# Two stages change places in a transformer layer, and a float32 copy of the normalised input goes

### Which function is being tuned?

```python
x = x + attn(layernorm(x))        # x: 16 x 2048 x 1024
x = x + ffn(layernorm(x))

def attn(x):
    delta = sigmoid(x @ W_t.T + b_t) * 0.99 + 0.01
    Bu = x @ W_b.T + b_b                        # 16 values
    h = scan(exp(A * delta), Bu)                # h_t = a_t h_(t-1) + Bu_t
    y = h @ W_c.T + b_c + x * D
    return y @ W_o.T + b_o

def ffn(x):
    h = bitlinear(x, w_fc) + gate * (x @ v.T @ fast_b.T @ u.T)   # 4096 wide
    r = maximum(h, 0)
    return bitlinear(r * r, w_proj)
```

### What was edited?

In the main loop, `emit_front2(i + 2)` moves behind `emit_back2(i + 1)`. In `emit_front1b` the three passes over the tile (multiply into `xn32`, subtract in place, copy to bfloat16 `xnb`) become four rounds of two chunks: multiply into `tmp2`, subtract straight into `xnb`. `xn32` no longer holds the normalised input, so `emit_back1` multiplies by D from the bfloat16 `xnb`. The wait for the output store moves to the place where `xn32` is now first written. Three waits guard `tmp2`.

```diff
     def emit_front1b(j, rs):
-        def _mults(ve, j=j, rs=rs):
-            wait(ve, "vector", "s_S", rs)
-            if j >= 2:
-                wait(ve, "vector", "s_out%d" % (j % 2), 16 * ((j - 2) // 2 + 1))
-            ve.tensor_tensor(out=qA, in0=mA, in1=rstdA, op=ALU.mult)
-            for dc in range(DCH):
-                last = ve.tensor_tensor(out=xn32[:, p, dc], in0=src[:, dc],
-                                        in1=rstdA, op=ALU.mult)
...
-            for dc in range(DCH):
-                last = ve.tensor_tensor(out=xn32[:, p, dc], in0=xn32[:, p, dc],
-                                        in1=qA, op=ALU.subtract)
...
-            inc(ve.tensor_copy(out=xnb[:, p], in_=xn32[:, p]), "s_V")
+        for pp in range(DCH // 2):
+            def _m1(ve, j=j, pp=pp, rs=rs, first=first, prev_s1=prev_s1):
+                if first:
+                    wait(ve, "vector", "s_S", rs)
+                    wait(ve, "vector", "s_V", run["tmp2"])
+                    ve.tensor_tensor(out=qA, in0=mA, in1=rstdA, op=ALU.mult)
+                else:
+                    wait(ve, "vector", "s_V", prev_s1)
+                ve.tensor_tensor(out=tmp2[:, 0], in0=src[:, 2 * pp],
+                                 in1=rstdA, op=ALU.mult)
+                inc(ve.tensor_tensor(out=tmp2[:, 1], in0=src[:, 2 * pp + 1],
+                                     in1=rstdA, op=ALU.mult), "s_V")
...
+                wait(ve, "vector", "s_V", md)
+                ve.tensor_tensor(out=xnb[:, p, 2 * pp], in0=tmp2[:, 0], in1=qA,
+                                 op=ALU.subtract)
+                inc(ve.tensor_tensor(out=xnb[:, p, 2 * pp + 1], in0=tmp2[:, 1],
+                                     in1=qA, op=ALU.subtract), "s_V")
...
     def emit_back1(j):
-                ve.tensor_scalar(out=tmp2[:, 0], in0=xn32[:, p, 2 * pp],
+                else:
+                    wait(ve, "vector", "s_V", run["tmp2"])
+                ve.tensor_scalar(out=tmp2[:, 0], in0=xnb[:, p, 2 * pp],
...
-                inc(ve.tensor_scalar(out=tmp2[:, 1], in0=xn32[:, p, 2 * pp + 1],
+                inc(ve.tensor_scalar(out=tmp2[:, 1], in0=xnb[:, p, 2 * pp + 1],
...
         def _wo_stt(ve, j=j):
+            if j >= 2:
+                wait(ve, "vector", "s_out%d" % (j % 2), 16 * ((j - 2) // 2 + 1))
...
     def emit_back2(j, sq2_done):
...
                     wait(ve, "vector", "s_S", rs)
+                    wait(ve, "vector", "s_V", run["tmp2"])
...
         if i + 2 < nt:
             emit_front1b(i + 2, rs1)
-            emit_front2(i + 2)
         if i + 1 < nt:
             emit_back2(i + 1, s2)
+        if i + 2 < nt:
+            emit_front2(i + 2)
```

More of the change, by code:

```diff
@@ L523, in build_nc @@
     ffa_last = {}
-    run = {"statsv1": 0, "wo_stt": 0, "final": 0, "yb": 0}
+    run = {"statsv1": 0, "wo_stt": 0, "final": 0, "yb": 0, "tmp2": 0}
     def emit_front1(j):
@@ L599, in emit_front1b @@
         src = x_s[:, p]
-        def _mults(ve, j=j, rs=rs):
-            wait(ve, "vector", "s_S", rs)
-            if j >= 2:
-                wait(ve, "vector", "s_out%d" % (j % 2), 16 * ((j - 2) // 2 + 1))
-            ve.tensor_tensor(out=qA, in0=mA, in1=rstdA, op=ALU.mult)
-            last = None
-            for dc in range(DCH):
-                last = ve.tensor_tensor(out=xn32[:, p, dc], in0=src[:, dc],
-                                        in1=rstdA, op=ALU.mult)
-            inc(last, "s_V")
@@ L627, in emit_front1b, with _s1 @@
-        blk.vector(_xnbcast)
-        ln1c_done[j] = ctr["s_V"]
+        first = True
+        prev_s1 = 0
+        for pp in range(DCH // 2):
[10 more added lines that the diff above has]
+                                     in1=rstdA, op=ALU.mult), "s_V")
+            blk.vector(_m1)
+            md = ctr["s_V"]
+            def _s1(ve, j=j, pp=pp, md=md):
+                wait(ve, "vector", "s_V", md)
[3 more added lines that the diff above has]
+                                     in1=qA, op=ALU.subtract), "s_V")
+            blk.vector(_s1)
+            prev_s1 = ctr["s_V"]
+            first = False
@@ L630, in emit_front2 @@
+        ln1c_done[j] = run["tmp2"] = ctr["s_V"]
     def emit_front2(j):
@@ L745, in emit_back1 @@
             prev_ybp = ctr["s_V"]
-        yb_done[j] = run["yb"] = ctr["s_V"]
+        yb_done[j] = run["yb"] = run["tmp2"] = ctr["s_V"]
         wod = {}
@@ L870, in emit_back2 @@
             first = False
-        ln2_done[j] = ctr["s_V"]
+        ln2_done[j] = run["tmp2"] = ctr["s_V"]
     def emit_ffnA(i):
```

### What does the profiler show before the change?

One profiled execution on the slowest core, in us unless ns is written; L12 is line 12 of the kernel. 1 busy time (PEld: TensorE's weight loads), 2 busy tenths in 40 slices (PEclk: granted clock), 3 DMA queues, 4 the chain that ended last, 5 costly groups with the idle time before them and its releaser, 6 DMA issues.

```text
span 2183.5 us, 14875 instructions; the slowest of 8 cores (2169.4 to 2183.5 us)
## 1 busy us (share of the span) xinstructions
PE 1364.4 (62%) x5768; PEld 614.7 (28%) x5768; DVE 920.1 (42%) x933; ACT 333.1 (15%) x392; POOL 26.9 (1%) x42
## 2 busy tenths in 40 slices
PE   2444454124389548944894489448955894598498
PEld 0111254101134213411341234123412331243243
DVE  1777777555521642163216421642163316312410
ACT  1111122010230022002200220022002200310120
POOL 0000000000000000000000000000000000000000
PEclk9666676657699769976996799679967996799799
DMA  5333356411033402330242124212521150134023
GB/s 120 115 116 115 116 146 195 140 57 38 0 116 118 152 20 97 137 133 21 96 163 107 39 77 173 96 39 77 192 78 58 60 215 14 58 109 180 25 105 140
DMA packets 73237, 221.44 MB, mean 101 GB/s; under 512 B 4512, under 2 KB 37280, under 8 KB 54720
## 3 DMA queue, kind: packets, MB, share of 16 engines
q1 hardware_dynamic: 60208, 167.79, 22.5%
q0 software_dynamic: 12960, 52.69, 6.7%
HBM read 189.28 MB, written 33.55 MB: 102 GB/s over the span
## 4 chain that ended last, share of the span: by engine, by line
PE 59%; DVE 28%; issue 5%; ACT 4%; DMA 3%; DVEq 0%; POOL 0%; POOLq 0%; ACTq 0%; SPq 0%
PE pb L887 21%; PE pb L936 20%; PE pb L758 6%; PE pb L318 3%; DVE xn L618 2%; PE pb L431 2%; DVE xn L608 2%; DVE cb L344 2%; DVE xnb L538 2%; DVE cb L345 2%; DMA woT_b<-woT 1%; PE pb L638 1%; PE pb L546 1%; DVE e1t L671 1%; DVE cb L460 1%
## 5 line engine op out<-in xcount | busy, mean ns | idle before, releaser
L887 PE MATMUL pb<-xnb,wcmb_st 128*128 128x512 bf16 x2048 | 461.8, 390 | 196.6 <-DVE xnb L866 187.6
L936 PE MATMUL pb<-r2b,wproj_st 128*128 128x512 bf16 x2048 | 445.1, 380 | 6.7 <-DVE r2b L916 6.7
L887 PEld LDWEIGHTS pb<-xnb,wcmb_st 128*128 128x128 bf16 x2048 | 204.0, 100 | 454.4 <-issue 225.8
L936 PEld LDWEIGHTS pb<-r2b,wproj_st 128*128 128x128 bf16 x2048 | 200.5, 98 | 250.3 <-issue 12.0
L916 DVE TENSOR_TENSOR r2b<-r2b 128x4096 bf16<-128x4096 bf16 x32 | 73.3, 2292 | 412.0 <-ACT r2b L908 412.0
L953 DVE TENSOR_TENSOR xn<-xn,pb 128x512 f32<-128x512 f32 x64 | 44.0, 687 | 373.9 <-PE pb L936 373.9
L908 ACT ACTIVATE r2b<-pb 128x512 bf16<-128x512 f32 x256 | 152.6, 597 | 278.1 <-PE pb L887 278.0
L758 PE MATMUL pb<-yb,woT_b 128*128 128x512 bf16 x512 | 129.1, 419 | 12.5 <-DVE yb L739 12.5
L638 PE MATMUL pb<-xnb,wbtT_b 128*16 128x512 bf16 x64 | 28.6, 626 | 164.7 <-DVE xnb L626 164.7
L658 ACT ACT_TABLE_LOAD x8 | 10.3, 1283 | 662.2 <-DVE but L651 662.2
L546 PE MATMUL pb<-xb,ones_b 128*128 128x512 bf16 x64 | 28.5, 624 | 131.0 <-DVE xb L539 131.0
(11 more groups left out here) (109 smaller groups left out, 1182.3 us busy)
## 6 DMA issues: line engine op xcount, KB each, us to landing
wcmb_st<-wcmb_sc SPq DMA_DIRECT2D x64, 1024.0 KB, 4.8
wproj_st<-wproj_sc SPq DMA_DIRECT2D x64, 1024.0 KB, 4.9
x_s<-xT POOLq DMA_DIRECT2D x8, 2048.0 KB, 8.5
yT<-xn POOLq DMA_DIRECT2D x8, 2048.0 KB, 8.7
wsl<-wfcT SPq DMA_DIRECT2D x4, 2048.0 KB, 9.8
wslB<-wfcT SPq DMA_DIRECT2D x4, 2048.0 KB, 9.7
wcmb_sc<-wr POOLq DMA_DIRECT2D x8, 1024.0 KB, 4.1
wsl<-wprojT SPq DMA_DIRECT2D x4, 2048.0 KB, 10.7
```

The source lines that it names most:

```text
L887: i2 = te.matmul(pb[b][:], wcmb_st[:, hs % 2, dc, (hc % 4) * 128:(hc % 4 + 1) * 128], xnb[:, p, dc], start=(dc == 0), stop=(dc == DCH - 1))
L936: i2 = te.matmul(pb[b][:], wproj_st[:, oc % 2, kc, :], r2b[:, kc], start=(kc == 0), stop=(kc == hch - 1))
```

### What were the times without the change?

| | |
|---|---|
| time, median of 2 | 2186.96 us (2186.32 to 2187.6) |
| the profiled execution | 2185.09 us |
| its span, slowest core | 2183.5 us (cores 2169.4 to 2183.5) |
| TensorE, matmuls busy | 1364.4 us, 62% |
| VectorE busy | 920.1 us, 42% |
| ScalarE busy | 333.1 us, 15% |
| mean granted TensorE clock, slowest core | 0.807 |

### What did the forecast say?

TensorE's 27.87 us idle time, ended by VectorE's second norm, was the bound. Net 19.4 - 5.5 = 13.9 us on six tiles (83 us), about 1 us for each of two first normalisations, less half of 10 us: 2107 us, range 2088 to 2128.

### What happened to the run time?

The edit saved 3.5% of the run time.

| | before | after |
|---|---|---|
| time, median | 2187.06 us (8 runs) | 2110.12 us (9 runs) |
| ratio to before | | 0.965, 95% interval 0.9639 to 0.9661 |
| the profiled execution's span | 2183.5 us | 2108.5 us |
| mean granted TensorE clock, slowest core | 0.807 | 0.828 |

The change saves 77 us, 3.5%. One run of each kernel was in a slower state (2383.07 and 2197.27 us); the ratio leaves it out. The timeline of the kernel after shows the same boundary as the earlier trace rows, here of core 5. Its columns are start, duration, engine, line and operation; the idle time before is in brackets.

What follows compares the result with a forecast made beforehand.

Steps and rivals of the forecast that it cites:

- The give-back: Feed-forward start: the gate's exponentials, now ahead of the relus on ScalarE, return 5.5 us of the 19.4 us per tile.
- The relu's term: ScalarE at the feed-forward start: gate chain 10.1 us, table load 1.28, relu 0.60; first relu ends after about 11.8 us.
- the term for the first two groups: TensorE at the feed-forward start: with two PSUM buffers it goes on to the third group after about 6.3 us.
- The clock's price: After TensorE's stall: eight matmuls at half speed cost up to 1.7 us a tile, 10 us in all; half taken.
- The rival by which the clock would stay down for 64 matmuls: After the stall: half speed costs 13.6 us a tile, eating the gain, about 2185 us; within 2%: 0.06.
- The norm's term: First norm on VectorE: new form takes 11.9 us, like the second norm; two first normalisations save about 1 us each.
- the path's term: VectorE, squares' end to second norm's statistics: 31.3 us falls to 11.9 us, so the path loses 19.4 us per tile.
- the stall: TensorE in the feed-forward start waits 5.5 us per tile for the first relu, after two groups.

### Why was the prediction right?

The prediction was 2107 us, with a range of 2088 to 2128 us; the kernel took 2110.12 us, against 2187.06 us before.

**The main cause is the order of two stages in VectorE's queue.** Before, the gate stage of tile i+2 stood ahead of the second norm of tile i+1, for which TensorE's next feed-forward stage waits. The statistics of that norm came 31.3 us after the squares; after the change they come 11.6 us after them. With the order changed alone the kernel took 2129.84 us, with the norm's rewriting alone 2171.68 us, against 2188.57 us for the kernel before on the same chip: 59 and 17 us. The prediction took 19.4 us per tile off the path, as 31.3 us of gate stage and norm less a norm of 11.9 us; the trace has 50.74 us from the squares' end to the feed-forward start before and 31.04 us after, 19.7 us less.

**The give-back, the part of the gain that returns as a new wait, was foreseen, and is a little larger.** The gate's exponentials now stand ahead of the relus on ScalarE, and TensorE, with two PSUM buffers, can do only two groups without a relu. The prediction had a wait of 5.5 us, the first relu's end at about 11.8 us less two groups at 6.3 us; the wait is 6.0 to 6.3 us. The relu's term held: its rows add up to 12.0 us, and the first relu ended 11.57 us after the stage's start. The error is in the term for the first two groups: it took them at 6.3 us from the trace of before, and they took 5.4 to 5.7 us. At one boundary of each kernel their mean granted clock was 0.65, against 0.58 before. Why it was higher is not shown: TensorE now starts them after 12.7 to 14.2 us of idle time and not after 28 us, but with the old order and the new norm the same 16 matmuls took 5.5 to 6.4 us after 28 us of idle time. With both exponentials left out, and a constant in place of the gate, the wait was gone, the stage took 67.43 us (75.67 us with them), and the kernel 2051.09 us. The Trainium skill, page "ScalarE: Activation LUTs", section "What ACT_TABLE_LOAD costs", gives about 1283 ns for a table load, and by the trace it is 1.28 us. By its section "Table sets: the hidden batching unit" relu lies in every set, and only a change of set needs a load; here the second exponential and the first relu behind it each had a load in front. By the page these two, 2.6 us by their rows, need not be there; no run here left them out.

**The clock's price was too small.** The prediction took half of 1.7 us per tile for a fall of the clock in the wait. The 240 matmuls behind the wait took 54.28 us in the mean; with the wait filled by 26 unused matmuls the clock stayed at 1.00 and they took 51.96 us. So the fall costs 2.3 us on a tile, the time of some 11 of these matmuls at the full clock (51.96 us for 240), where the prediction counted eight matmuls and halved that. The rival by which the clock would stay down for 64 matmuls and eat the whole gain, 13.6 us a tile, is out: at most 2.8 us were lost. The Trainium skill, page "TensorE: Matmul & The Clock Gate", Part 1, says that the clock gate passes only two levels and that the number of slow matmuls at a kernel's start changes from run to run. The trace agrees on the levels, with 0.50 right behind the wait and, with the wait filled, 1.00 in the long stretch behind it. Of the number it shows the like at the restarts within one run, with 53.27 to 54.80 us for the same 240 matmuls from tile to tile.

**The norm's term was too small as well, and made good for it.** The prediction gave the shorter first norm about 1 us: inside the 19.4 us it took 11.9 us for a norm that had taken 12.9 us, and it named 1 us each for the prologue's two. VectorE's part did fall by only 1.3 us (12.9 to 11.6 us). But with the norm's rewriting alone the pass fell by 2.4 us (215.10 to 212.67 us). Some 0.6 us of the rest is TensorE's small projections, which ran at a higher granted clock on some tiles (5.6 us in the mean, against 6.2 us); the last 0.5 us has no single place.

Together: on five passes the mean went from 215.10 to 202.16 us, 12.9 us less, where the prediction had 13.9 less half of 1.7, that is 13.05 us. The stretch from the output projection to the feed-forward start fell by 20.3 us where the path's term had 19.4. The first half of the feed-forward grew by 7.95 us where the stall and half the clock's fall made 6.35. The stretches that the prediction left alone gave 0.8 us and took 0.2 us. The mechanism held; that the net fits to a tenth of a microsecond is luck in part, errors that cancel. Over the whole program they do not quite. The prediction's terms make 78.3 us on six tiles and 2 us in the prologue; by the means of the eight cores the main loop fell by 74.1 us and the prologue by 2.7 us. Most of the difference is the pass of tile 6, which has the new wait without the gain: its terms make a loss of 6.35 us, and it lost 9.4 us. That is about what lies between the 2107 us predicted and the 2110 us measured.

One stage of the kernel before could have given the give-back without a sum: in the prologue a gate stage stood directly in front of the first feed-forward stage. TensorE waited there 8.6 us for the relu, more than the 6.0 to 6.3 us of the loop now, because the two groups ahead of the wait took only 3.6 us there. But the first half of that stage as a whole took 75.76 us, 8.0 us more than in the loop, and the change added 7.95 us.

### What carries over to other kernels?

When an in-order queue holds work that nobody needs soon ahead of work that the busiest engine waits for, exchange the two; but follow the moved work on every engine that it uses: here its two small functions on ScalarE came to stand in front of the next stage's relus. Price that as the chain's length to the first relu's end, less what TensorE can do with its free PSUM buffers, plus a clock that must come up again (2.3 us here). Look in the trace for a place where the new order already occurs, such as a prologue: the length of the whole stage there (75.76 us against 75.67 us in the changed loop) was a better forecast than its wait alone (8.6 against 6.0 to 6.3 us). A bound on what is left is known too: the same kernel with the gate's two exponentials left out, and so with another result, ran 59 us faster. No run here shows how much of that another place for them would give.

### What did the runs show that was not expected?

- Behind a wait of 6 us inside a dense stage TensorE restarted at 0.50 of its clock, and the restart cost 1.3 to 2.8 us. Every pass has several restarts, and how long each stays slow changed between kernels and from tile to tile: the first-norm statistics took 6.2 to 6.3 us before, and 4.7 to 6.4 us after. So a saving of 1.3 us on VectorE became 2.4 us on the pass, and a saving of 2.2 us at one restart became 1.5 us. What decides the length of a restart is not shown.
- Multiplying by D from the bfloat16 copy costs VectorE the same as from float32: 484 ns for 128x512 either way.
- The load of ScalarE's table, 1.28 us, stood in front of every exponential, also when the function before it on that engine was an exponential.
